# A new task table for the net, norm and routing work among the scan units, with fifteen C products on VectorE and extra identity matmuls

## The edit

The step numbers become two tables, one for each chunk, with the spacing within a pair (`AFTER`) also set by chunk; a block's task never comes before that of the block ahead of it. Fifteen C products of chunk 1 are on VectorE instead of eight. In chunk 0 one state is summed on VectorE instead of three, in chunk 1 three (4, 9, 15) instead of four (1, 5, 9, 13). Thirty-two matmuls of the identity with itself, whose result nothing reads, go between steps 0 and 14.5 of chunk 1's scan.

```diff
--- before.py
+++ after.py
@@ -54,23 +54,25 @@
 
 def hc_on_pool(q, i):
 
-    return True if q == 0 else i % 8 != 3
+    return i not in VECTOR_C[q]
 
 
 def sum_on_vector(q, n):
 
-    return n % 4 == 1 if q == NQ - 1 else n in (3, 7, 11)
-
-
-
-PRELUDE = (("x1", 1), ("mean", 2), ("xc", 4), ("sq", 5), ("var", 6), ("vc", 8), ("pw", 9), ("dg", 10), ("rb", 11),
-           ("xn", 12), ("h2", 13), ("r1", 14), ("tg", 16), ("r2", 17), ("top", 18), ("ex", 19), ("sel", 20),
-           ("rt", 22), ("st", 23), ("srb", 24, 0), ("srb", 24, 1), ("sre", 25, 0), ("sre", 25, 1),
-           ("srb", 26, 2), ("srb", 26, 3), ("sre", 27, 2), ("sre", 27, 3), ("bd", 27))
-PAIRS = ((14.1, 17.1, 32, 40, 48, 56, 64, 70), (14.1, 17.1, 32, 40, 48, 56, 64, 70))
-NEXT_UP, TO_TANH, TO_SCALED, TO_GATED, TO_DOWN, NEXT_DOWN = 1.5, 5, 6, 7, 10, 0
-LAST = 84
-READY = 28
+    return n in VECTOR_SUMS[q]
+
+
+
+STEPS = ("x1", "mean", "xc", "sq", "var", "vc", "pw", "dg", "rb", "xn", "h2", "r1", "tg", "r2", "top", "ex", "sel",
+         "rt", "st", "srb0", "srb1", "sre0", "sre1", "srb2", "srb3", "sre2", "sre3", "bd")
+STEP_AT = ((1, 3, 4, 5.0, 5.5, 8.0, 7.0, 10.0, 11.0, 11.5, 11.5, 14.5, 16.5, 16.0, 17.5, 18.0, 18.5, 20.0, 22.0, 23.0, 23.5, 23.0, 24.5, 25.0, 27.0, 27.5, 27.5, 27.5), (1, 0.5, 1.0, 4.5, 5.0, 7.5, 9.5, 11.5, 6.5, 12.0, 13.0, 17.0, 17.5, 18.5, 21.0, 19.5, 21.5, 22.5, 24.5, 24.0, 27.5, 27.5, 27.5, 29.0, 30.5, 31.5, 31.5, 29.5))
+PAIR_AT = ((16.6, 20, 30.0, 36.0, 36.5, 49.0, 58.0, 67.5), (17, 21.0, 33.0, 35.5, 37.5, 53.5, 55.5, 66.5))
+AFTER = ((1.0, 6.0, 6.5, 10.0, 12.0, 3.0), (4.0, 9.5, 10.5, 10.5, 16.0, 4.5))
+SCALED_FROM = (27.5, 22.0)
+KEEP = ((0.0, 2), (0.5, 2), (1.5, 2), (3.0, 1), (3.0, 4), (8.0, 3), (8.5, 2), (9.5, 2), (11.0, 3), (11.5, 2), (12.0, 1), (12.0, 3), (13.0, 1), (14.0, 1), (14.5, 3))
+VECTOR_C = ((), (12, 13, 19, 20, 22, 23, 27, 29, 30, 34, 43, 51, 55, 59, 61))
+VECTOR_SUMS = ((3,), (4, 9, 15))
+LAST = 90
 
 
 def in_psum(q, i):
@@ -86,12 +88,20 @@
 def expert_steps(q):
 
     base = (UNITS + SUM_LAG - 1) * q
-    at = [(base + h, (what, q, *k)) for what, h, *k in PRELUDE]
+    at = []
+    for name, step in zip(STEPS, STEP_AT[q]):
+        what, part = (name[:-1], (int(name[-1]),)) if name[:3] in ("srb", "sre") else (name, ())
+        at += [(base + step, (what, q, *part))]
+    next_up, to_tanh, to_scaled, to_gated, to_down, next_down = AFTER[q]
+    ready = SCALED_FROM[q]
+    first = Counter()
     for m in range(NM):
-        pair, second = PAIRS[q][m // 2], m % 2
-        at += [(base + pair + second * NEXT_UP, ("up", q, m)), (base + pair + TO_TANH, ("th", q, m)),
-               (base + max(pair + TO_SCALED, READY), ("ys", q, m)), (base + max(pair + TO_GATED, READY + 1), ("g", q, m)),
-               (base + max(pair + TO_DOWN, READY + 5) + second * NEXT_DOWN, ("dn", q, m))]
+        pair, second = PAIR_AT[q][m // 2], m % 2
+        for what, step in (("up", pair + second * next_up), ("th", pair + to_tanh),
+                           ("ys", max(pair + to_scaled, ready)), ("g", max(pair + to_gated, ready + 1)),
+                           ("dn", max(pair + to_down, ready + 5) + second * next_down)):
+            first[what] = max(first[what], step)
+            at += [(base + first[what], (what, q, m))]
     at += [(base + LAST, ("fin", q, o)) for o in range(DT)] + [(base + LAST, ("out", q, o)) for o in range(DT)]
     return at
 
@@ -188,7 +198,7 @@
     first += [(1 + 3 * kk + 12 * k, ("mm", g, kk)) for k, g in enumerate(MOD_COLS[1:]) for kk in range(DT)]
     first += [(40, ("mv", 1))]
     first += [(46 + 4 * dt, ("xr", dt)) for dt in range(DT)]
-    rest = scan_units(1) + expert_steps(0) + expert_steps(1)
+    rest = scan_units(1) + expert_steps(0) + expert_steps(1) + [(h, ("keep", h, n)) for h, n in KEEP]
     for at in (first, rest):
         order += [task for _, task in sorted(at, key=lambda x: x[0])]
     return order
@@ -1037,6 +1047,11 @@
                         t = eng.transpose(banks[i % 4][:, j * 128:j * 128 + 128], XT[:, 4 * c + j, dt * 128:dt * 128 + 128],
                                           ID[:])
                     t.then_inc(S["tr"], 1)
+                elif what == "keep":
+
+                    eng.wait_ge(S["red"], UNITS)
+                    for _ in range(k[1]):
+                        eng.matmul(banks[3][:, 0:128], ID[:], ID[:], start=True, stop=True)
                 elif what == "cvp":
 
                     j, = k
```

## The program it belongs to

```python
mod = (silu(c) @ wmod).reshape(4, 6, 1, -1)          # sa, ca, ga, sb, cb, gb; the gates kept off zero
h = layernorm(x) * (1 + ca) + sa
# scan, per sequence: conv over 4 taps, then for 16 states n of each of 512 channels d
delta = softplus(dt @ dtproj_w.T + dtproj_b)
H[t] = exp(delta[t] * A) * H[t-1] + delta[t] * B[t] * u[t]
y[t] = sum_n H[t, d, n] * C[t, n] + u[t] * D_skip
x = x + ga * y
h = layernorm(x) * (1 + cb) + sb
logits = tanh(h @ Wg1.T) @ Wg2.T                     # top 2 of 8, softmax of the two
up = h @ Wup + bup                                   # 512 -> 2048 (8 experts of 256)
out = sum_e score_e * (silu(up_e) @ Wdown_e + bdown_e)
x = x + gb * out
```

## Where the time went without the edit

| What | Measured |
|---|---|
| Median of three runs | 388.14 us |
| Profiled execution, its own time | 388.13 us |
| Span of the profile (slowest core) | 386.2 us |
| Spans of the eight cores | 379.0 to 386.2 us |
| Mean granted TensorE clock, eight cores | 0.882 to 0.914 |
| PE busy | 329.1 us (85%) |
| DVE busy | 249.8 us (65%) |
| POOL busy | 201.0 us (52%) |
| ACT busy | 184.1 us (48%) |

### Its profile

How to read it: one execution, slowest core, us unless ns; L and a number is a source line. 1 busy time by engine, 2 the same in 40 slices (tenths; PEclk the granted TensorE clock), 3 DMA queues, 4 the chain that set the end, 5 groups by cost and what they waited for, 6 DMA issues and landing times. The chain is left out here.

```text
span 386.2 us, 5716 instructions; the slowest of 8 cores (379.0 to 386.2 us)
## 1 busy us (share of the span) xinstructions
PE 329.1 (85%) x1656; PEld 270.6 (70%) x1656; DVE 249.8 (65%) x537; ACT 184.1 (48%) x388; POOL 201.0 (52%) x281
## 2 busy tenths in 40 slices
PE   8159999699999969698549969989896998999995
PEld 8148335599989859685336748868675876788884
DVE  3678549788887988978787798397924325013122
ACT  1167178978888878786136362253410124001010
POOL 5450000699888968888789599699840000000000
PEclk9865799699999998999667957999987898599998
DMA  6998000403354415741010011111000010000001
GB/s 177 316 286 301 0 1 7 110 19 93 108 178 121 143 50 162 219 148 53 27 52 31 29 54 49 33 50 34 0 2 1 0 58 0 0 0 2 0 0 54
DMA packets 18782, 28.65 MB, mean 74 GB/s; under 512 B 2544, under 2 KB 8240, under 8 KB 18752
## 3 DMA queue, kind: packets, MB, share of 16 engines
q1 hardware_dynamic: 18752, 28.29, 24.2%
HBM read 27.17 MB, written 1.11 MB: 73 GB/s over the span
## 5 line engine op out<-in xcount | busy, mean ns | idle before, releaser
L376 POOL TENSOR_TENSOR DB<-DU,BC 128x256 f32<-128x256 f32 x128 | 97.0, 762 | 26.7 <-DVE H L887 26.0
L387 POOL TENSOR_TENSOR HC<-H,BC 128x256 f32<-128x256 f32 x120 | 90.3, 754 | 0.9 <-DVE H L887 0.9
L673 ACT ACTIVATE pb<-RD,AN 128x256 f32<-128x256 f32 x125 | 59.1, 476 | 60.1 <-DVE H L887 58.8
L1102 PE MATMUL pb<-DIAG,DUT 128*128 128x128 f32 x512 | 72.7, 290 | 12.0 <-DVE EA L862 5.0
L1102 PEld LDWEIGHTS pb<-DIAG,DUT 128*128 128x128 f32 x512 | 67.6, 202 | 18.3 <-issue 11.6
L1127 PE MATMUL pb<-HC,ID 128*128 128x256 f32 x200 | 63.5, 424 | 4.9 <-POOL HC L387 4.0
L1208 PE MATMUL pb<-H,WM 128*128 128x256 f32 x256 | 63.7, 402 | 0.0
L1218 PE MATMUL pb<-G,WD 128*128 128x256 f32 x256 | 58.6, 385 | 0.0
L1208 PEld LDWEIGHTS pb<-H,WM 128*128 128x128 f32 x256 | 51.7, 204 | 9.4 <-issue 1.5
L1218 PEld LDWEIGHTS pb<-G,WD 128*128 128x128 f32 x256 | 49.4, 194 | 7.0
L862 DVE SCALAR_TENSOR_TENSOR EA<-EA,pb 128x512 f32<-128x512 f32 x64 | 43.3, 676 | 15.3 <-ACT EA L656 11.0
(11 more groups left out here) (138 smaller groups left out, 325.1 us busy)
## 6 DMA issues: line engine op xcount, KB each, us to landing
BC<-bcs SPq DMA_DIRECT2D x32, 256.0 KB, 3.3
WM<-in_wmod SPq DMA_DIRECT2D x8, 512.0 KB, 11.6
WD<-in_wdT SPq DMA_DIRECT2D x8, 512.0 KB, 5.0
WM<-in_wupT SPq DMA_DIRECT2D x8, 512.0 KB, 6.2
WM<-in_wmodA SPq DMA_DIRECT2D x4, 512.0 KB, 12.0
XT<-in_x SPq DMA_DIRECT2D x2, 512.0 KB, 6.5
XT<-in_x SPq DMA_DIRECT2D x1, 1024.0 KB, 11.2
XR<-in_xT SPq DMA_DIRECT2D x1, 1024.0 KB, 10.9
```

Of the source, the lines that this page charges most:

```text
L376: eng.tensor_tensor(DB[:, (q * UNITS + i) % NDB], DU[:, dt, main_of(q)], bc_slot(q, n)[:, 0:CH], ALU.mult).then_inc(sem, 1)
L387: eng.tensor_tensor(HC[:, (q * UNITS + i) % NHC], H[:, (q * NS + n) % NH, dt], c_part(q, n), ALU.mult).then_inc(sem, 1)
L673: eng.activation(main_decay(q, i), RD[:, dt, PRE + q * CH:PRE + q * CH + CH], ACT.Exp, scale=AN[:, dt, n:n + 1]).then_inc(S["em"], 1)
L1102: t = eng.matmul(banks[2 + i % PDB_BANKS][:, j * 128:j * 128 + 128], DUT[:, dt, j * 128:j * 128 + 128], DIAG[:, n % NDI, j], start=True, s ...
```

## On the chip

New time over old: 0.9425, so faster.

The changed kernel takes 364.55 us (median of 4 runs, 363.69 to 366.18); the kernel before, in the same rounds, 387.89 us. The ratio is 0.9425, with a 95% interval of 0.9345 to 0.9505: faster by 5.75%, or 23.3 us. I had forecast 376 us with a range of 365 to 386: the direction was right, the gain about half of what came, and the median lies 0.45 us under the range. The profiled execution took 363.69 us, its span is 361.9 us. Medians here are over all executions, ratios and intervals over the fast ones alone, since in some executions the cores of one die run at a lower clock and the time is some per cent longer.

The account below looks back on a forecast made before the run. From the end of chunk 1's scan TensorE alone was taken to set the end. Gains of 8, 1.7, 2.5 and 1.5 us, less 1.5 us of waiting, summed to 12.2 us, giving 376 us, range 365 to 386.

Parts of the forecast that it names:

- The mean of chunk 1 starts 8 us earlier: End of chunk 1's scan: state 15's sum off TensorE and seven fewer GpSimd C products start the mean about 8 us earlier.
- One block less behind the mean: Behind chunk 1's mean: a down and an up block fill the 3.26 us gap ahead, leaving one block less, 1.7 us.
- The gap ahead of the mean filled: At chunk 1's mean and the pair behind it: most of the 3.3 us low-clock loss goes, 2.5 us.
- An up block among the score broadcasts: Chunk 1's routing: an up block among the broadcasts spares the slow up block behind them, 1.5 us.
- all four terms: From chunk 1's mean on: one block less 1.7, filled gap 2.5, up block among broadcasts 1.5, against 1.5 us waiting.
- 1.5 us of waiting at the norm's broadcast: Behind chunk 1's mean: only one down block hides the way from variance to norm's broadcast, costing 1.5 us.
- The identity matmuls are worth nothing: Early in chunk 1's scan: they fill time in which GpSimd and the norm set the pace, given no gain.
- The strongest way to a slower kernel: Steps 30 to 37.5: five net pairs, 17 us of TensorE, cost the scan ten microseconds; 393 us, slower chance 0.07.

## Looking back

### Why the prediction was right about the direction and short by half

The main cause: the two new step tables, which leave TensorE less time idle and less time at the low clock. The kernel before with nothing but the tables took 371.92 us, 16.8 us less than the 388.73 beside it, of 23.3 in all. There TensorE did the same work in 318.9 us instead of 329.1, at a mean granted clock of 0.908 instead of 0.882, and idled 51.0 instead of 57.1. With chunk 0's table alone put back the changed kernel took 376.75 us, with chunk 1's alone 373.24, against 364.55. In the full change TensorE's busy time (328.1 us) and its idle time (33.8) say less, as 9.8 us of the busy time are the identity matmuls. The other 7.4 us (371.92 to 364.55) came with the sums, the C products and the identity matmuls; without these last the time is 365.73 us.

Point by point, in the slowest cores' traces:

- **The mean of chunk 1 starts 8 us earlier, through the sums and the C products: the step that was mis-sized.** It starts 15.2 us earlier (296.09 to 280.89). I had let GpSimd's last C product end at 281.33 us; that row was only GpSimd's last piece on the chain. GpSimd's timeline has four more, up to 284.74:

```profile
281.97 2.77 POOL L387 TENSOR_TENSOR HC<-H,BC 128x256 f32<-128x256 f32 x4
```

In the changed kernel it ends at 275.57, 9.2 us earlier, where I had counted 5.3 for seven products fewer. TensorE's last sum stood 8.1 us behind it (292.83) and now stands 1.9 (277.43): 6.2 us more. The two make the 15.2 but for 0.2. This second part is the work of the tables, to which I gave nothing there: with the tables alone the last sum is 2.0 us behind GpSimd. Taking the last state's sum off TensorE, which I held responsible, is worth at most 0.9 us of it: with all the old sums back the gap is 2.8.

- **What the sums and the C products give: about the 8 us, in another way.** From the kernel with the tables alone to the changed one the mean moves from 290.32 to 280.89 us, 9.4 us (8.2 on the median core), the identity matmuls included. With the old sums the time was 369.77 us and the median core's mean 6.4 us later, with the old C products 368.16 us and 5.6 us later; GpSimd's last product ended at 282.54 and 279.83 instead of 275.57 us. The effects do not add.
- **What I left out of the way to the mean.** Chunk 0's mean comes 2.1 us earlier (2.8 on the median core); the old sums alone put it back by 1.5 us there. The routing's second matmul moved ahead of the first two up blocks, and the way from its first matmul to the transposed scores fell from 13.0 to 9.2 us; with the first two pairs of up blocks back near their old places the way was 12.4 us, the mean 5.6 us later on the median core and the time 368.26 us. And from the routing's last step `bd` to chunk 1's mean 64.6 us became 55.3 with about the same work: TensorE's waits of 6.6 us in that stretch, 3.26 of them ahead of the mean, went away, and its slow stretches became shorter.
- **One block less behind the mean, 1.7 us: right.** Five blocks of chunk 0 are left behind it instead of six.
- **The gap ahead of the mean filled, so the clock stays up, 2.5 us: right, a little low.** The mean takes 1.78 us instead of 3.75, and the two blocks behind it 3.45 instead of 4.70: 3.2 us. At 280.9 to 286 us the granted clock is 1.00. The Trainium skill, "TensorE: Matmul & The Clock Gate", section "What's actually happening", says that the throttled state is the default and that activity releases it; the trace agrees, with 3.75 us behind a gap of 3.26 us and 1.78 without one.
- **An up block among the score broadcasts, 1.5 us: mis-sized on the slowest core.** From the transposed scores over the broadcasts, `bd` and five net blocks it was 18.87 us and is 14.70: 4.2 us. The slow stretch behind the broadcasts was three pieces before (`bd` 3.41, an up block 3.71, four down blocks 7.98 for 6.92) and is one down block now (3.45). With chunk 1's old table all three came back: 3.61, 3.78 and 8.23 us. 1.7 + 3.2 + 4.2 = 9.1 us, the whole difference from the mean to the end. The chain of the kernel before has

```profile
327.20 3.41 PE pb L1196 x8
...
334.33 7.98 PE pb L1218 x32
```

and on core 4, which is near the median core, TensorE's timeline has the same three pieces as

```profile
323.07 1.88 PE L1196 MATMUL pb<-STR,BDN 16*128 16x256 f32 x8
324.88 3.67 PE L1208 MATMUL pb<-H,WM 128*128 128x256 f32 x8
328.39 7.07 PE L1218 MATMUL pb<-G,WD 128*128 128x256 f32 x32
```

Only the up block is slow there, and the same two terms are 1.9 us for the filled gap and 1.0 for the broadcasts. So the median core gained 4.4 us from the mean to the end (81.4 to 77.0), close to the 4.2 that I had for all four terms, partly because the errors cancel; the slowest core gained 9.1, as it also lost a slow stretch that most cores did not have.

- **Against it, 1.5 us of waiting at the norm's broadcast: wrong here.** There is none. In the run with chunk 1's old table the wait is there, 1.54 us, and with chunk 0's old table 2.11.
- **The identity matmuls are worth nothing: right within what can be measured.** Without them 365.73 us, ratio 0.9436 against 0.9425, though the granted clock at 190 to 200 us falls from 0.94 to 0.67.
- **The strongest way to a slower kernel, five close net pairs that starve the scan: it did not come.** At 240 to 250 us VectorE was busy 3.53 and GpSimd 6.27 us of 10, hardly less than before (3.54 and 6.80), where the pairs stood further apart, and GpSimd's last product still came 9.2 us earlier. TensorE is full there in both kernels. That the scan catches up later for that reason was not tested.

So the places in the tail were right, and the sum fell short on two terms: the way to chunk 1's mean, where I gave the tables nothing, and the slow stretch behind the score broadcasts on the slowest core. What the other steps and pairs of chunk 0's table each give was not separated.

### What to carry to other kernels

When one in-order engine sets the end, follow its queue through the whole stage and not only through the last wait: count its idle time and its time at the low clock there, since that is what a new order can win: the tables alone took 6.1 us off TensorE's idle time and 10.2 us off its busy time for the same work. Don't read the gain from idle time that filler has filled. Put the short matmul that starts a long chain on other engines ahead of the bulk work that doesn't depend on it, and keep some bulk for the chain's waits (undoing that order cost the changed kernel 3.7 us). Put a full-size block among runs of tiny matmuls: `bd` took 1.73 us with one and 3.41 or 3.61 without on the slowest cores. Read more than the slowest core, which may carry a loss that the others don't. Filling idle time with work that nobody needs raised the granted clock from 0.67 to 0.94 and moved the time by about 1 us; GpSimd was busy 8.3 to 10 of 10 us in that stretch.

### What the hardware showed that I had not expected

A C product on VectorE takes 0.4 to 0.9 us (0.39 the shortest of both kernels), but on the slowest core one took 4.99 us in the kernel before and 5.00 with chunk 0's old table; in the changed kernel the longest took 0.97. In the kernel before six of the eight cores have such a product. VectorE's timeline of the kernel before:

```profile
265.31 0.75 DVE L887 TENSOR_TENSOR_SCAN H<-pb,HL,DB 128x256 f32<-128x256 f32 x1 [0.62 <-POOL DB L376]
265.98 4.99 DVE L387 TENSOR_TENSOR HC<-H,BC 128x256 f32<-128x256 f32 x1
270.89 0.74 DVE L887 TENSOR_TENSOR_SCAN H<-pb,HL,DB 128x256 f32<-128x256 f32 x1
```

GpSimd's timeline of the same time:

```profile
268.60 1.40 POOL L376 TENSOR_TENSOR DB<-DU,BC 128x256 f32<-128x256 f32 x2
269.96 0.72 POOL L387 TENSOR_TENSOR HC<-H,BC 128x256 f32<-128x256 f32 x1
271.70 0.72 POOL L376 TENSOR_TENSOR DB<-DU,BC 128x256 f32<-128x256 f32 x1 [1.02 <-DVE H L887]
```

GpSimd ran its products back to back until 270.68 us, and VectorE's product ended 0.3 us later. The Trainium skill, "SBUF — State Buffer", section "Who interferes with whom", says that the port pair which the two engines share is an exclusive lock, and that a VectorE instruction with two SBUF inputs contends with a GpSimd instruction that reads SBUF. The trace agrees, with the addition that the wait lasted over about seven GpSimd instructions, not one; that the scans before and behind it, which take one of their inputs from PSUM, stayed at 0.75 us fits as well. No run here isolates it. It does not explain the late mean of the kernel before: on the two cores without such a product (longest 0.90 us) chunk 1's mean starts at 294.3 and 296.1 us, on the other six at 293.2 to 297.4.

TensorE can also be shown busy without a break and still be slow: at 220 to 230 us of the changed kernel it is busy 10.00 us at a granted clock of 0.56. Before that it had waits of 0.39 and 0.61 us and ran the score broadcasts, whose stationary operands have 16 rows; which of the two brought the clock down no run separates.
